# Graph attention on one core: plain chunks of 1919 edges with a carried first slot, queries and residual per node ahead of the loop, one-hot rows by ScalarE

## What was changed

- Chunks are plain runs of 1919 edges (15 x 128 slots, of which slot 0 is kept for a carry): 105 of them for 200,000 edges, and one more for each chunk that spans more than 128 nodes.
- A node that lies over two chunks is carried: its maximum goes into slot 0 of the next chunk's scores, and its sums go through DRAM (`sum_rows`) into slot 0 of the next chunk's values. The running state and its factors fall away.
- Queries (three bf16 parts) and the residual sum are computed per node in the projection stage, stored to DRAM, and loaded per chunk.
- The one-hot rows come from ScalarE (15 Abs of 128 x 128, then 4 Relu) instead of TensorE and an eviction.
- `rows2` lays a tile's rows out as two separate blocks of 128 rows.

The core of the diff:

```diff
-G = 17
+G = 15
+    EC = C - 1
+    J = -(-E // EC)
         def rows2(t, base):
             d = t.shape[1]
-            return bass.AP(t.tensor, base, [[2 * d, P], [d, 2], [1, d]])
+            return bass.AP(t.tensor, base, [[d, P], [P * d, 2], [1, d]])
 # SP queue, projection stage
             def load_tile(t, base):
                 sp.wait_ge(x_T, t.done())
+                sp.wait_ge(res_sum, t.done())
                 sp.dma_start(xt[:, t.par], rows2(x, base)).then_inc(x_in[t.par], 16)
+            def store_res(t, base):
+                sp.wait_ge(res_sum, t.done(credit=2))
+                sp.dma_start(rows2(res_dram, base), res[:, t.par]).then_inc(res_out[t.par], 16)
 # TensorE, projection stage; the order stays transpose_x(t + 1), project(t)
             def project(t):
                 pe.wait_ge(x_Tc, t.done(credit=2))
                 pe.wait_ge(kv_add, t.done())
+                pe.wait_ge(q_add, t.done())
                 for j in range(2):
...
+                    for kh in range(2):
+                        last = nc.tensor.matmul(bank[6 + t.par][:, j * D:(j + 1) * D],
+                                                xT[:, t.par, (2 * j + kh) * P:(2 * j + kh + 1) * P],
+                                                wq[:, kh], start=(kh == 0), stop=(kh == 1))
                 last.then_inc(kv_mm, 1)
 # VectorE, projection stage
             def add_bias(t):
                 v.wait_ge(kv_mm, t.done(credit=2))
+                v.wait_ge(q_low, t.done())
+                v.tensor_tensor(qf[:, t.par], bank[6 + t.par] ..., bc(bq_w[:, :], 1, 2), ALU.add).then_inc(q_add, 1)
                 v.wait_ge(kv_out[t.par], t.landed())
                 for j in range(2):
                     last = v.tensor_tensor(kvs[:, t.par, j], bank[2 + 2 * t.par + j][:, :], bkv[:, :], ALU.add)
                 last.then_inc(kv_add, 1)
+                v.wait_ge(q_hi, t.done(credit=2))
+                v.wait_ge(q_mid, t.done())
+                v.tensor_tensor(qrest[:, t.par], qf[:, t.par], qb[:, t.par, :, 0:D], ALU.subtract).then_inc(q_rest, 1)
+                v.wait_ge(x_in[t.par], t.landed())
+                v.wait_ge(res_out[t.par], t.landed())
+                v.scalar_tensor_tensor(out=res[:, t.par], in0=xt[:, t.par], scalar=skc[:, 4:5], in1=bc(ba_w[:, :], 1, 2),
+                                       op0=ALU.mult, op1=ALU.add).then_inc(res_sum, 1)
+                v.wait_ge(q_mid, t.done(credit=2))
+                v.tensor_tensor(qb[:, t.par, :, 2 * D:3 * D], qrest[:, t.par], qb[:, t.par, :, D:2 * D], ALU.subtract)\
+                    .then_inc(q_low, 1)
 # SP queue, loop
+            def carry_sums(c, s):
...
+                sp.wait_ge(acc_rdy, c.plus(-1).at())
+                sp.dma_start(acc_dram, acc[:, :]).then_inc(carry_out, 16)
+                sp.wait_ge(carry_out, c.at(16))
+                sp.wait_ge(gat[c.slot][0], c.landed(32))
+                sp.dma_start(kv[0:1, c.slot, 0, D:2 * D], bass.AP(acc_dram.tensor, row, [[WC, 1], [1, D]]))\
+                    .then_inc(carry_in, 16)
+                sp.dma_start(z_first[0:1, :], bass.AP(acc_dram.tensor, more, [[WC, 1], [1, H]])).then_inc(carry_in, 16)
 # ScalarE, loop
+            def onehot_rows(c, t):
+                g0, gn = FOURS[t]
+                act.wait_ge(agg_done, c.plus(-1).at(NT, t + 1))
+                for g in range(g0, g0 + gn):
+                    last = nc.scalar.activation(onehot[:, g], nu_p[:, :], ACT.Abs, scale=-1.0,
+                                                bias=u[:, c.slot, g + 1:g + 2])
+                last.then_inc(oh_abs, 1)
+                act.wait_ge(oh_abs, c.at(NT, t + 1))
+                group = onehot[:, g0:g0 + gn].rearrange("p g k -> p (g k)")
+                nc.scalar.activation(group, group, ACT.Relu, scale=-1.0, bias=ones[:, 0:1]).then_inc(oh_cp, 1)
+            def copy_sums(p):
+                act.wait_ge(agg_done, p.at(NT))
+                act.wait_ge(carry_out, p.at(16))
+                nc.scalar.activation(acc[:, :], ps_agg[:, 0:WC], ACT.Copy).then_inc(acc_rdy, 1)
 # VectorE, loop: merge_a, merge_b and dropped fall away
             def weigh(c, t):
                 if t == 0:
                     v.wait_ge(ex_rdy, c.at())
+                    v.wait_ge(carry_in, c.at(32))
...
 # TensorE, loop: window_x_T, window_q, window_q_rest, boundary and onehot_unit fall away
```

More of the change, by code:

```diff
@@ L70, in gnn_program @@
     W = -(-N // P)
[L71 to L75, removed]
+    EC = C - 1
+    J = -(-E // EC)
+    JX = J + 8
+    assert JX <= P
+    SM = R3 * ((W + JX + 2) // R3)
     WC = D + H
+    QW = 3 * D
     KP = 2 * D + H
     assert SM <= 512
-    TAIL = 16 * (-(-(6 * C + 16) // 16))
-    EP = 1 + E + TAIL
+    TAIL = 16 * (-(-(JX * EC + C + 16 - E) // 16))
+    EP = 2 + E + TAIL
     NPAIR = -(-N // (2 * P))
@@ L119, in on_kv @@
                 run *= n
+            if dt == BF16:
+                whole = bass.AP(kv, slot * SLOT + first, [[R3 * SLOT, shape[0]], [1, run // 2]]).bitcast(BF16)
+                return whole.rearrange("p (a b c) -> p a b c", a=shape[1], b=shape[2])
             ap = bass.AP(kv, slot * SLOT + first, [[R3 * SLOT, shape[0]]] + steps)
@@ L126, in gnn_program @@
         lower = on_kv(0, 3840, [P, P])
-        diff = on_kv(0, 3968, [P, P])
         wa_dh = on_kv(0, 4096, [P, 2, D])
[L129 to L139, removed]
-        padi = on_kv(2, 0, [16, 2 * (TAIL // 16)], I32)
[L141 to L144, removed]
+        qf = on_kv(0, 4608, [P, 2, 2, D])
+        qrest = on_kv(0, 5632, [P, 2, 2, D])
+        cmp = on_kv(1, 0, [P, 1024])
+        qb = on_kv(1, 1024, [P, 2, 2, QW], BF16)
+        zero_rows = on_kv(1, 2560, [P, D])
+        wide = on_kv(1, 3072, [KC, G, P])
+        act_a = on_kv(1, 5000, [P, SM])
+        act_b = on_kv(1, 5300, [P, SM])
+        nb_t = on_kv(1, 5600, [P, SM])
+        base_t = on_kv(1, 5900, [P, SM])
+        iota_s = on_kv(1, 6200, [P, SM])
+        iota_w = on_kv(1, 6500, [P, P])
+        padi = on_kv(2, 0, [16, 2 * (TAIL // 16)], I32)
+        xt = on_kv(2, 2700, [P, 2, 2, D])
+        xT = on_kv(2, 3724, [P, 2, 512])
+        kvs = on_kv(2, 4748, [P, 2, 2, 2 * D])
+        res = on_kv(2, 6796, [P, 2, 2, D]) if 6796 + 1024 <= SLOT else on_kv(1, 6700, [P, 2, 2, D])
+        assert 2 * (TAIL // 16) <= 2700 and 6796 <= SLOT and SM <= 300 and 6700 + 1024 <= SLOT
         ident = sb("ident", [P, P])
         ident_b = sb("ident_b", [P, P], BF16)
-        minus_b = sb("minus_b", [P, P], BF16)
-        ones_b = sb("ones_b", [P, P], BF16)
+        nu_p = sb("nu_p", [P, P])
         bcol = sb("bcol", [P, 4, 2])
@@ L223, in gnn_program @@
         wts_in = sem("wts_in")
-        row_in = sem("row_in")
-        drow_in = sem("drow_in")
+        knots_in = sem("knots_in")
+        zeros_in = sem("zeros_in")
+        pool_knots = sem("pool_knots")
+        zero_rdy = sem("zero_rdy")
+        last_out = sem("last_out")
         pads_in = sem("pads_in")
@@ L246, in gnn_program @@
         kv_out = [sem("kv_out0"), sem("kv_out1")]
+        q_add = sem("q_add")
+        q_hi = sem("q_hi")
+        q_rest = sem("q_rest")
+        q_mid = sem("q_mid")
+        q_low = sem("q_low")
+        q_out = [sem("q_out0"), sem("q_out1")]
+        res_sum = sem("res_sum")
+        res_out = [sem("res_out0"), sem("res_out1")]
         idx_in = [sem(f"idx_in{b}") for b in range(R3)]
-        xw_in = [sem(f"xw_in{b}") for b in range(R3)]
+        q_in = [sem(f"q_in{b}") for b in range(R3)]
         xr_in = [sem(f"xr_in{b}") for b in range(R3)]
@@ L374, in _ @@
                 for b in range(2):
+                    x_here = sp.snap(i * (2 * STEP) + b * STEP)
                     x_next = sp.snap(i * (2 * STEP) + (b + 2) * STEP)
                     load_tile(Tile2(i, b + 2), x_next)
+                    store_res(Tile2(i, b), x_here)
             load_tile(Tile2(PL, 0), (N - 2 * P) * D)
+            for b in range(2):
+                store_res(Tile2(PL - 1, b), (2 * PL - 2 + b) * STEP)
+            sp.wait_ge(res_out[1], 16 * (PL + 1))
+            store_res(Tile2(PL, 0), (N - 2 * P) * D)
             n = turns(sp)
             sp.wait_ge(pads_in, 96)
+            sp.wait_ge(zeros_in, 48)
+            for k in range(2):
+                sp.wait_ge(q_out[k], 16 * (PL + 2 - k))
+                sp.wait_ge(res_out[k], 16 * (PL + 2 - k))
             def load_chunk(c, s):
@@ L385, in load_chunk @@
                 second = sp.snap(first + 1)
-                node = sp.value_load(nb_i[0:1, bass.ds(s + 2, 1)], min_val=0, max_val=(N - P) * D)
+                rows = sp.value_load(query_i[0:1, bass.ds(s + 2, 1)], min_val=0, max_val=N * QW)
                 sp.wait_ge(q_used, c.plus(-R3).at(NQ))
@@ L417, in _ @@
                     load_chunk(c.plus(R3), R3 * i + b + R3)
+                    carry_sums(c, R3 * i + b)
                     load_residual(c, R3 * i + b)
[L419 to L422, removed]
+                    store_rows(c.plus(-2), R3 * i + b)
```

(137 more changed lines are left out.)

444 lines of the change are left out of this document (168 added, 276 removed).

## The program it belongs to

```python
k = einsum('nhd,hde->nhe', (h @ Wk.T + bk).reshape(n, H, DK), rel_att)
q = (h @ Wq.T + bq).reshape(n, H, DK)
v = einsum('nhd,hde->nhe', (h @ Wv.T + bv).reshape(n, H, DK), rel_msg)
score = einsum('ehd,ehd->eh', q[dst], k[src]) * rel_pri / sqrt_dk
ex = exp(score - segment_max(score, dst)[dst])
attn = ex / segment_sum(ex, dst)[dst]
t = segment_sum(v[src] * attn[:, :, None], dst).reshape(n, D_OUT)
y = x + (t @ Wa.T + ba) * sigmoid(skip) + x * (1 - sigmoid(skip))
out = layernorm(y)
```

## Where the time went without the edit

| stretch (us) | PE | DVE | ACT | POOL | PE clock | DMA share |
|---|---|---|---|---|---|---|
| 0 to 60 (tables, weights) | 7.51 | 31.35 | 1.49 | 6.55 | 1.00 | 0.22 |
| 120 to 200 (projection) | 80.00 | 26.54 | 12.54 | 0.00 | 1.00 | 0.56 |
| 280 to 320 (loop begins) | 32.84 | 28.94 | 12.34 | 30.30 | 0.72 | 0.75 |
| 1000 to 2000 (loop) | 924.28 | 863.28 | 471.90 | 710.02 | 0.96 | 0.70 |

### Its profile

The page is one execution under the profiler, slowest core; times in us unless marked ns, Lnnn a source line. Parts: engine busy times, 40 slices in busy tenths (PEclk is TensorE's granted clock), DMA queues, the critical chain, the costliest instruction groups (busy, mean ns, idle before and its releaser), DMA issues.

```text
span 2720.4 us, 54489 instructions
## 1 busy us (share of the span) xinstructions
PE 2448.2 (90%) x13850; PEld 1681.8 (62%) x13850; DVE 2185.9 (80%) x4794; ACT 1174.3 (43%) x3662; POOL 1731.8 (64%) x1743
## 2 busy tenths in 40 slices
PE   1999899999999999999999999999999999999996
PEld 1444566666666666666666666666666666666664
DVE  5333688888888888888888888888898888888886
ACT  0111344444444444444444444444454444444443
POOL 0000777767767677767776777767776777677674
PEclk9999799999999899989999999999998999899998
DMA  1555777767767667666776767767676676676688
GB/s 61 181 204 185 217 216 220 215 195 207 207 189 205 190 204 210 197 194 199 208 211 192 203 195 208 211 191 205 197 205 196 204 205 199 191 214 193 202 182 144
DMA packets 228036, 534.05 MB, mean 196 GB/s; under 512 B 65718, under 2 KB 105398, under 8 KB 227990
## 3 DMA queue, kind: packets, MB, share of 16 engines
q0 software_dynamic: 137504, 451.03, 58.1%
q1 hardware_dynamic: 83462, 57.17, 7.5%
q10 hardware_dynamic: 7056, 25.69, 2.3%
HBM read 494.71 MB, written 40.63 MB: 197 GB/s over the span
## 4 chain that ended last, share of the span: by engine, by line
PE 61%; DVE 17%; issue 15%; ACT 4%; DVEq 1%; DMA 0%; ACTq 0%; POOL 0%; POOLq 0%
PE bank L674 28%; PE bank L643 10%; PE bank L554 6%; DVE prod L1180 5%; PE bank L625 4%; PE bank L689 3%; ACT qs L810 3%; PE bank L690 2%; PE bank L682 2%; DVE tu L1219 2%; DVE ys L1213 1%; PE bank L664 1%; PE bank L630 1%; DVE dexp L1234 1%; PE bank L589 1%
## 5 line engine op out<-in xcount | busy, mean ns | idle before, releaser
L493 POOL DMA_INDIRECT kv<-kv_rows,src_l x1717 | 1725.2, 1005 | 950.9 <-issue 759.7
L674 PE MATMUL bank<-kv,onehot 128*128 128x264 f32 x3366 | 871.6, 399 | 0.0
L1180 DVE TENSOR_TENSOR prod<-kv,bank 128x512 f32<-128x512 f32 x900 | 567.5, 649 | 269.1 <-PE bank L643 268.2
L643 PE MATMUL bank<-qs,onehotT 128*128 128x256 bf16 x5118 | 727.9, 283 | 3.2 <-DVE prod L1180 3.2
L674 PEld LDWEIGHTS bank<-kv,onehot 128*128 128x128 f32 x3366 | 614.1, 194 | 99.2
L643 PEld LDWEIGHTS bank<-qs,onehotT 128*128 128x128 bf16 x5118 | 510.4, 101 | 182.3 <-issue 50.9
L1187 DVE TENSOR_REDUCE score<-prod 128x32 f32<-128x1024 f32 (+1 forms) x500 | 530.7, 1061 | 17.2
L1271 DVE TENSOR_TENSOR kv<-kv 128x1024 f32<-128x1024 f32 (+1 forms) x495 | 507.3, 1058 | 0.0
L837 ACT ACTIVATE onehot<-bank 128x512 f32<-128x512 f32 (+1 forms) x495 | 241.3, 530 | 596.4 <-PE bank L608 534.7
L846 ACT ACTIVATE onehotT<-bank 128x512 bf16<-128x512 f32 (+1 forms) x505 | 258.5, 533 | 243.1 <-PE bank L625 242.1
L554 PE MATMUL bank<-wkv,kv 128*128 128x512 f32 x392 | 176.8, 594 | 0.0
(11 more groups left out here) (220 smaller groups left out, 2422.3 us busy)
## 6 DMA issues: line engine op xcount, KB each, us to landing
kv<-kv_rows,src_l POOLq DMA_INDIRECT x1717, 3.8
kv_rows<-kv ACTq DMA_DIRECT2D x49, 512.0 KB, 3.1
xw<-x SPq DMA_DIRECT2D x102, 128.0 KB
result<-yy SPq DMA_DIRECT2D x101, 128.0 KB
xr<-x SPq DMA_DIRECT2D x99, 128.0 KB, 3.6
kv<-x SPq DMA_DIRECT2D x49, 256.0 KB, 2.6
dst_l<-dst_pad SPq DMA_DIRECT2D x102, 9.5 KB
src_l<-src_pad SPq DMA_DIRECT2D x102, 8.5 KB
```

The costliest lines, as they stand in the source:

```text
L493: pool.indirect_dma_start(out=kv[:, c.slot, g, 0:2 * D], out_offset=None, in_=kv_dram, in_offset=bass.IndirectOffsetOnAxis(ap=src_l[:, c.s ...
L643: last = nc.tensor.matmul(ps_q[q % 3][:, (g - g0) * D:(g - g0 + 1) * D], onehotT[:, k.slot, g], qs[:, k.slot, part], start=(part == 0), st ...
L674: last = nc.tensor.matmul(ps_agg[:, 0:WC], onehot[:, g], kv[:, c.slot, g, D:D + WC], start=(g == 0), stop=(g == G - 1))
L1180: v.tensor_tensor(prod[:, q // 2 % 2, g0 % 4:g0 % 4 + gn], kv[:, k.slot, g0:g0 + gn, 0:D], ps_q[q % 3][:, 0:gn * D].rearrange("p (g d) -> ...
```

## Measured

Change in run time: +20.0%.

The changed kernel takes 3265.31 us (median of 4 runs, 3262.76 to 3266.66) against 2721.9 us for the kernel before: a ratio of 1.2001, 95% interval 1.198 to 1.2022. It is 543 us slower. The profiled execution has a span of 3264.9 us at a mean granted clock of 0.844 (before: 0.947).

A forecast was written before the change was run, and what follows sets the result against it. The prediction took GpSimd's gathers as the loop's floor and a serial load-to-residual chain as the projection's limit. 2722 - 234 (loop) + 445 (projection) - 12 (tables) gave about 2920; predicted 2900 us, range 2780 to 3050.

The forecast's parts named there:

- The main cause: Projection stage: next x load waits for VectorE's residual sum, so prefetching ends and one chain repeats; about 445 us more.
- 13 us per tile: Projection stage: chain of 12 us per tile, taken as 13 because the granted clock may fall; 49 tiles.
- VectorE's part: Projection chain: four VectorE steps per tile of 0.7, 1.3, 0.6 and 0.65 us.
- an issue of 0.35 us: Projection chain: issue of the x load, counted in front of its 2.6 us load.
- TensorE's part: Projection chain: transposes of 0.6 us, then the projection with its queries, 3.5 + 1.7 us per tile.
- the tables: Table work before the projection stage: claimed to save about 12 us.
- I estimate 20.5 us: Loop: time per chunk, from 24.1 us before; 105 chunks in 2152 us against 99 in 2386, gaining 234.
- the forecast's sum: Whole kernel: 2722 - 234 + 445 - 12, about 2920 us; the likeliest case was placed at 2900.
- The work itself: Loop, per chunk: TensorE falls to about 17 us and VectorE from 20.8 to about 17.7.
- the floor of the busiest engine: Loop: GpSimd needs 1.30 us per gather, so 15 gathers need 19.5 us per chunk.
- The carried sums' way through DRAM: Loop: store of about 3.6 us, read and ScalarE's copy just fit beside VectorE's work before the first weighing.
- The case that the forecast named as the strongest against itself: Projection chain only 9 us per tile (+250), loop at GpSimd's 19.5 us (-340): 2620 us; chance of faster 0.08.

## Looking back

### Why the prediction was right in its direction and too low in its time

The forecast was 2900 us, 2780 to 3050; the kernel took 3265.3.

**The main cause was named, and was sized a little low.** The change makes the load of an x tile wait for the residual sum of the tile whose buffer it takes over, which VectorE forms only after that tile has been projected, while TensorE transposes the next tile before it projects the present one. That ends the prefetch, and the stage becomes one chain of load, transposes, projection and four VectorE steps. With the residual sum formed one tile earlier, and no other change, the kernel took 2848.6 us: 417 of the 543 us lost came back, and TensorE was busy for 258.6 of the stage's 264 us. The forecast took 13 us per tile; the trace shows 14.3 (42 tiles in 600 us). In one tile read from the trace (302 to 317 us), VectorE's part was right (3.14 us against 3.25). The load came out right by luck (2.94 us from its issue against 2.95): the forecast added an issue of 0.35 us to the 2.6 us that the load took in the kernel before, which are already counted from the issue, and in the changed kernel the load takes 3.1 us (median) from issue to landing. Whether the new layout of a tile's rows or the added stores lengthen it is not shown. TensorE's part took 7.34 us against 5.8, because after the wait it runs at the low clock at first (granted clock 0.50 up to 312 us, then 1.00), for which the forecast had set aside 1 us. The stage was to cost 445 us and the tables to save 12, 433 net; they cost 502 and saved 21, 482 net.

The Trainium skill (DMA: Bandwidth & Descriptors, Anatomy of one DMA) gives about 2.0 us plus bytes over 436 GB/s for one DMA that GpSimd issues; for 256 KB that is an estimate of 2.6 us. This load is issued by another queue, and the trace shows 2.94 us from its issue to the transposes that it releases, a little more.

**The step that failed is the loop: "I estimate 20.5 us: 105 chunks in 2152 us against 99 in 2386, a gain of 234."** The loop lost 63 us instead, which is 297 of the 345 us between the forecast's sum (2920) and the measured time. Two terms were wrong. The number of steps is 108, because one chunk spans more than 128 nodes and steps come in threes: 3 x 22.7 = 68 us. And a chunk takes 22.7 us, not 20.5: 105 x 2.2 = 231 us. The 20.5 came from the floor of the busiest engine, GpSimd at 19.5, plus 1 us without a stated reason. The work itself was sized about right: 17.9 us per chunk of TensorE against 17, and 18.1 of VectorE against 17.7. But the two are not limits side by side. TensorE's sums hold back the spread queries (the queries of a chunk's nodes, copied to its edges) that VectorE's next list begins with, and that list ends with the weights that the next sums need. The forecast left this ring of waits out. The runs split the 2.2 us that it missed per chunk. With the residual sum formed a tile earlier, and the late reduction that TensorE's transposes of `mlc` wait for moved up, the kernel took 2792.8 us at 22.1 us per chunk, so the late reduction is 0.6 of the 2.2; in that kernel the ring is 9.3 us of TensorE up to the second pair of spread queries, then 12.4 us of VectorE's list, 21.7 in all. With the first two spread pairs issued ahead of the sums besides, and ScalarE's and VectorE's order adjusted to it, the kernel took 2679.1 us at 20.85, so the hand-over is about 1.3 more, and VectorE's wait for the spread pairs went from 328.7 us (in 2000) to nothing. How much of the 1.3 is ScalarE's order, or the clock that rose with it, stays open, and so does the last 0.35 us down to 20.5.

**What was not the cause.** The carried sums' way through DRAM hardly held anything by its waits (16.3 us of waiting for the carried row in the whole run), as the forecast had it; no run took it away, and in the kernel with both moves the SP queue behind the store of the sums came out as long as VectorE's list. ScalarE's 15 small Abs per chunk, which the forecast did not weigh, cost nothing in the kernel as changed: without them it took 3270.8 us. With both moves in place, leaving them out gave 36 us. The longest new wait, TensorE's 3.4 us per chunk for `mlc`, was nearly removed by moving one reduction and ScalarE's masks up, and gave back only 48 us. The greater traffic (588 MB against 534) did not hold the loop either: the changed loop moved 204 GB/s, and the one with the loosened hand-over moved the same bytes at 220.

**The case that the forecast named as the strongest against itself**, 2620 us, joined a 9 us chain per tile with a loop at GpSimd's floor of 19.5 us per chunk; neither came about (14.3 and 22.7).

### What to carry to other kernels

Work put into a stage that streams tiles must not become a reader of the load buffer behind that stage's own results, or the prefetch is gone: look at which consumer frees the buffer, and place in the instruction order what needs only the loaded data ahead of what needs the products. To price a loop of engines that run in order, follow the ring of hand-overs once around and add it up; the busiest engine's work is only a lower bound, and the length of a wait does not say what its removal gives back. Where work is cut into equal runs, count the runs of the actual data, with the rounding to whole turns.

### What the runs showed of the hardware that was not expected

In a chain with waits the clock falls in each wait, and the low clock lengthens the chain. In the projection stage TensorE waits about 6.6 us per tile, and the granted clock of the stage is 0.74. In one tile it is 0.50 through the end of the wait and the first 3 us of work, and 1.00 soon after; the first four 512-column passes take 2.99 us where the next four take 1.88. With the residual sum formed a tile earlier, the same instructions run without that wait, and the stage's clock is 1.00. The forecast had allowed for a lower clock, though for less of it. In the loop the granted clock was 0.87 in the kernel as changed and 0.95 with the loosened hand-over, for 1958 and 1819 us of TensorE's busy time for the same 11337 matmuls.

ScalarE's 128 x 128 Abs takes 387 ns each, but in the changed kernel a run of four takes 1.26 us, 0.32 us apiece: they overlap in part, so the sum of the single durations overstates what they cost.

```profile
2006.77 1.26 ACT L838 ACTIVATE onehot<-nu_p,u 128x128 f32<-128x128 f32 x4
```
